# One mixture-of-experts kernel on one core: expert weights ordered by expert, their low halves all on VectorE, and eight fixed-expert blocks with stationary second-layer weights

## The diff under test

- The order of the 24 tiles is by pairs of experts: the W1 of a pair, then four tiles of W2 (two for each expert); the four tiles of W3 come behind the third pair. To this end the second layer's weights lie by expert (`w2_all`).
- All 24 low halves are made on VectorE. Fifteen hang on the attention's "s" pieces, at every sixth from piece 11 on (their high halves at every sixth from piece 8), three in the second sequence's tail, one just before the blocks and five in blocks 0 to 4. POOL makes none; it only issues the loads, four batches of them between the dispatches.
- The first eight blocks are experts 0 to 7 (`LEAD = E`); four of them are gathered by product (`BY_PRODUCT`), the next four loaded. In these eight blocks the second layer has its weights stationary: 48 products of 128 columns (`second_fixed`) with the output hidden unit by row, so that GELU reads it directly; there is neither `copy_z` nor `transpose_z`.
- In the remaining fifteen blocks `third_layer(i - 1)` stands ahead of `transpose_z(i)`.
- `block_table` moves from ahead of the first `split_1` into block 0, behind `split_1(2)`.

The diff, cut to its core:

```diff
-LEAD = 3
+LEAD = E
+BY_PRODUCT = 4
-NB = (2 * B * S + E * (P - 1) + LEAD) // P
+NB = 2 * B * S // P + E - 1
+PAIR_TILES = 1 + HC
+W3_AT = 3 * PAIR_TILES
...
-        sparse = 9
-        high_at = [14 + 7 * n if n < sparse else 73 + 2 * (n - sparse) for n in range(W_EARLY)]
-        low_at = [v + (4 if n < sparse else 2) for n, v in enumerate(high_at)]
+        in_units = W3_AT
+        high_at = [8 + 6 * n for n in range(in_units)]
+        low_at = [v + 3 for v in high_at]
+        in_tail = {("on", B - 1, 0): in_units, ("aT", B - 1): in_units + 1, ("route", B - 1): in_units + 2}
+        in_blocks = {0: W3_AT + HC, 1: W3_AT + HC + 1, 2: W3_AT + HC + 2, 3: W3_AT + HC + 3, 4: W3_AT + HC + 4}
...
 # POOL
-            for n in range(W_TILES - W_RING):
-                if n in POOL_LOW:
-                    low_part(n)
-                load_weights(n + W_RING)
+            by_count = [W_RING + lows_before(("count", 0)), W_RING + in_units + len(in_tail)]
+            for n in range(W_RING, by_count[0]):
+                load_weights(n)
...
             for k in range(2):
                 dispatch(0, k, slot0, x0_d, sent0)
+            for n in range(by_count[0], min(by_count[1], W_TILES)):
+                load_weights(n)
...
 # ScalarE
             for i in range(NB):
+                if i in in_blocks:
+                    high_part(in_blocks[i])
+                if i < LEAD:
+                    gelu2(i, of[i])
...
 # TensorE
+            def second_fixed(i):
+                s = i % 2
+                low_made(pe, w2_tile(i))
+                pe.wait_ge(h1_ready, i + 1)
+                if i >= 2:
+                    pe.wait_ge(gelu2_done, i - 1)
+                for m in range(HC):
+                    for k in range(HC):
+                        at_col = (i * HC + k) * HID + m * P
+                        for n, (wq, hq) in enumerate(PRODUCTS):
+                            ins = mm(bank(3 + s)[:, m * P:(m + 1) * P], w2_all[wq][:, at_col:at_col + P],
+                                     h1[:, s, hq, k * P:(k + 1) * P],
+                                     start=(k == 0 and n == 0), stop=(k == HC - 1 and n == len(PRODUCTS) - 1))
+                ins.then_inc(mm2_done, 1)
...
-                transpose_z(i)
...
                 if i:
                     third_layer(i - 1, of[i - 1])
+                if i >= LEAD:
+                    transpose_z(i)
...
 # VectorE
             copy_lead(1)
-            block_table()
             split_1(0)
             copy_lead(2)
-            low_part(W_EARLY)
             split_1(1)
-            for n in range(W_EARLY + 1, W_TILES - 2):
-                low_part(n)
+            mark_x(3)
+            low_part(in_units + len(in_tail))
...
+                else:
+                    split_2(i)
+                    if i:
+                        result(i - 1, of[i - 1])
+                if i + 3 < BY_PRODUCT:
+                    copy_lead(i + 3)
...
+                if i == 0:
+                    block_table()
+                if i in in_blocks:
+                    low_part(in_blocks[i])
```

More of the change, by code:

```diff
@@ L70 @@
 PREPARED = 5
-POOL_LOW = tuple(n for n in range(24) if n % 2 == 1 and n < 20 or n >= 22)
 ROW_B1, ROW_B2, ROW_FC, ROW_QK, ROW_UK, ROW_PROJ, ROW_UV, ROW_ET, ROW_IMG = (
@@ L139, in build @@
                 sb(n, [P, P], F32, pre)[:, :] for n in ("lw", "sq", "uk", "uv", "ukT", "uvT"))
-        w2_sb = [[sb(f"w2_sb{k}{q}", [P, E * HID], F16) for q in range(2)] for k in range(HC)]
+        w2_all = [sb(f"w2_sb{q}", [P, E * HC * HID], F16) for q in range(2)]
+        w2_sb = [[w2_all[q][:, k * E * HID:(k + 1) * E * HID] for q in range(2)] for k in range(HC)]
         zeros = w2_sb[HC - 1][1]
@@ L415, in w_tile @@
         def w_tile(n):
[L417 to L425, removed]
@@ new lines, in w_tile @@
+            two, part_no = divmod(n if n < W3_AT else n - HC, PAIR_TILES)
+            if part_no == 0:
+                return (W1[2 * two:2 * two + 2].rearrange("e p n -> p e n"),
+                        [t[:, 2 * two * HID:(2 * two + 2) * HID] for t in w1_all])
+            e, half = 2 * two + (part_no - 1) // 2, (part_no - 1) % 2
+            at_col = (e * HC + 2 * half) * HID
+            return (W2[e, 2 * half * P:2 * (half + 1) * P, :].rearrange("(k p) n -> p k n", p=P),
+                    [t[:, at_col:at_col + 2 * HID] for t in w2_all])
@@ L443, in build, with lows_before @@
+        def lows_before(piece):
+            at = schedule.index(piece)
+            return sum(1 for p in schedule[:at] if p[0] == "s" and s_index(*p[1:]) in low_at)
         block = ctx.enter_context(nc.Block())
@@ L695, in _ @@
                 dispatch(1, k, slot0, x0_d, sent0)
-            for n in POOL_LOW:
-                if n >= W_TILES - W_RING:
-                    low_part(n)
+            for n in range(by_count[1], W_TILES):
+                load_weights(n)
             for i in range(NB):
@@ L811, in _ @@
             act.wait_ge(pv_done, groups * KC)
-            act.wait_ge(a_done, a_at[("on", B - 1, R - 1)] + 1)
-            for n in range(W_EARLY, W_TILES):
+            for n in range(in_units, in_units + len(in_tail) + 1):
                 high_part(n)
@@ L1409, in _ @@
                 if kind == "s":
-                    if s_index(*arg) in low_at and low_at.index(s_index(*arg)) not in POOL_LOW:
+                    if s_index(*arg) in low_at:
                         low_part(low_at.index(s_index(*arg)))
@@ L1420, in _ @@
                     continue
+                if piece in in_tail:
+                    low_part(in_tail[piece])
                 dve.wait_ge(a_done, a_at[piece] + 1)
```

163 lines of the change are left out of this document (89 added, 74 removed).

## The program it belongs to

```python
a = attention(x)                 # 16 heads of 8, causal, one image key/value in front, projection
scores = a @ expert_tokens.T     # 8 experts, top 2 per token, each with weight 1/2
for i in range(8):               # a token goes through its two experts
    h = gelu(a @ W1[i] + b1[i])  # 128 -> 512
    h = gelu(h @ W2[i] + b2[i])  # 512 -> 512
    y = h @ W3[i] + b3[i]        # 512 -> 128
x = x + sum of y * w
x = x + second_layer(x)          # a modulation, then a capacity-limited top-2 expert layer
```

## The kernel as it stood

| | us |
|---|---|
| median of three runs | 419.63 (418.81 to 421.4) |
| span of the profiled execution | 431.4 |
| busy in it: PE, DVE, ACT, POOL | 311.5, 271.2, 183.2, 163.2 |

### Its profile

How to read it: one execution, slowest core, us unless ns; L and a number is a source line. 1 busy time by engine, 2 the same in 40 slices (tenths; PEclk the granted TensorE clock), 3 DMA queues, 4 the chain that set the end, 5 groups by cost and what they waited for, 6 DMA issues and landing times.

```text
span 431.4 us, 7928 instructions
## 1 busy us (share of the span) xinstructions
PE 311.5 (72%) x2495; PEld 190.2 (44%) x2495; DVE 271.2 (63%) x709; ACT 183.2 (42%) x406; POOL 163.2 (38%) x185
## 2 busy tenths in 40 slices
PE   1757599999876748544999999999925275786820
PEld 1553244444343213343566666666515243564710
DVE  3587768888857233569777677767665854544513
ACT  7340147766434663402444454455382206335602
POOL 8203004134311999768055222322330472054560
PEclk9966989999998858655999999999985775696975
DMA  5689913434110456411356111010002013111114
GB/s 191 230 211 277 403 72 92 138 92 140 52 49 5 153 186 196 140 44 57 97 183 210 33 33 26 27 32 21 14 21 97 25 50 84 36 47 37 32 40 147
DMA packets 23237, 43.31 MB, mean 100 GB/s; under 512 B 3661, under 2 KB 13612, under 8 KB 23070
## 3 DMA queue, kind: packets, MB, share of 16 engines
q0 software_dynamic: 8336, 26.47, 18.9%
q1 hardware_dynamic: 13758, 13.64, 11.8%
q10 hardware_dynamic: 1104, 2.70, 1.8%
HBM read 27.25 MB, written 15.30 MB: 99 GB/s over the span
## 4 chain that ended last, share of the span: by engine, by line
PE 51%; DVE 20%; issue 8%; DMA 7%; POOL 5%; ACT 5%; another core or an unknown queue 1%; SPq 1%; ACTq 1%; POOLq 0%; DVEq 0%
PE pair L1115 14%; PE bank L1239 4%; PE bank L1012 4%; PE bank L1125 3%; PE bank L1136 3%; PE pair L970 3%; PE pair L1103 3%; DVE mA L1427 3%; PE bank L990 3%; POOL w_sb L663 2%; DMA back<-y_rows 2%; PE pair L1227 2%; POOL y_rows L733 2%; DMA y_rows<-y_sb,id_now 2%; PE bank L1004 2%
## 5 line engine op out<-in xcount | busy, mean ns | idle before, releaser
L1115 PE MATMUL pair<-w_sb,h 128*128 x276 | 64.7, 385 | 6.2 <-DVE h L1550 6.2
L1427 DVE TENSOR_REDUCE mA<-pair 128x2 f32<-128x256 f32 (+3 forms) x64 | 50.8, 821 | 16.6 <-PE pair L972 15.8
L820 ACT ACTIVATE h<-pair,cols 128x128 f32<-128x128 f32 x92 | 26.2, 368 | 79.2 <-PE pair L1103 55.9
L808 ACT ACTIVATE p_ring<-bank 128x512 f32<-128x512 f32 (+1 forms) x88 | 45.4, 563 | 32.6 <-PE bank L993 32.6
L656 POOL DMA_DIRECT2D w_ring<-in_L_ffn_W_dram x24 | 18.3, 765 | 97.4 <-DVE w_sb L1368 76.3
L717 POOL DMA_INDIRECT y_rows<-y_sb,id_now x21 | 25.0, 1190 | 70.5 <-DVE y_sb L1571 68.0
L990 PE MATMUL bank<-qr,kr 128*128 128x512 bf16 (+3 forms) x128 | 36.3, 328 | 8.8 <-ACT p_ring L808 8.6
L684 POOL DMA_INDIRECT x_slots<-sent,slot x32 | 31.8, 994 | 28.6 <-DVE slot L1670 17.1
L1115 PEld LDWEIGHTS pair<-w_sb,h 128*128 128x128 f16 x276 | 25.8, 99 | 36.3 <-issue 8.4
L970 PE MATMUL pair<-kr,qr 128*128 128x128 bf16 (+3 forms) x128 | 33.7, 320 | 7.2 <-DVE mA L1427 6.2
L820 ACT ACTIVATE h<-bank,cols 128x128 f32<-128x128 f32 x92 | 26.6, 392 | 7.2 <-PE bank L1125 7.2
(11 more groups left out here) (298 smaller groups left out, 653.2 us busy)
## 6 DMA issues: line engine op xcount, KB each, us to landing
w_ring<-in_L_ffn_W_dram POOLq DMA_DIRECT2D x24, 512.0 KB, 4.5
x_slots<-w_sb POOLq DMA_DIRECT2D x2, 2064.0 KB, 19.9
fc_sb<-in_L_ffn_c_fc_dram POOLq DMA_DIRECT2D x4, 512.0 KB
cp_sb<-in_L_ffn_c_proj_dram POOLq DMA_DIRECT2D x4, 512.0 KB
back<-y_rows SPq DMA_DIRECT2D x8, 256.0 KB, 3.3
kr<-k_rows SPq DMA_DIRECT2D x8, 204.0 KB
qr<-q_rows SPq DMA_DIRECT2D x8, 192.0 KB
x_slots<-w_sb ACTq DMA_DIRECT2D x1, 1290.0 KB, 7.2
```

The lines of the kernel that those rows point to most:

```text
L808: act.activation(p_ring[:, w % P_RING, 0:width], bank(4 + v % 3)[:, 0:width], ACT.Exp).then_inc(exp_done, 1)
L820: ins = act.activation(to[:, c * P:(c + 1) * P], got[:, c * P:(c + 1) * P], ACT.Gelu, bias=cols[:, bass.ds(e * HC + (bias_row + c), 1)], s ...
L1115: ins = mm(bank(3), h1[:, s, hq, k * P:(k + 1) * P], w2_sb[k][wq][:, bass.ds(e * HID, HID)], start=(k == 0 and n == 0), stop=(k == HC - 1 ...
L1427: dve.tensor_reduce(mA[:, b, t, g * G + 2 * hp:g * G + 2 * hp + 2], got[:, :, 0:(t + 1) * P], AX_X, ALU.max).then_inc(a_used, 1)
```

## Timing with the edit

New time over old: 0.943, so faster.

The changed kernel takes 396.5 us (median of 4; before, beside it, 419.2). The ratio is 0.943, 95% interval 0.937 to 0.949: 5.7% faster, 23 us less. Forecast were 403.5 us and a range of 396 to 414; 0.943 of the 419.6 on which the forecast stood is 395.6, just under its low end.

What follows compares the result with a forecast made beforehand. Each stage had its own limit: POOL's low halves in groups 6 and 7, VectorE's chain at the blocks' start, TensorE in the loop. Terms summed to -16.5 us on the profiled 431.4, less 11.8 gave 403.1, stated 403.5; range 396 to 414.

Steps and rivals of the forecast that it cites:

- 4.7 of handing over: Attention groups 6 and 7: 4.7 us for ScalarE and TensorE handing over through three banks, added to 16.8, making 21.5.
- Attention before the first slot cast: Groups 1 to 5 and `tail(0)`: added low halves on VectorE cost +1.5 us in each of the two places.
- Groups 6 and 7: Last 24 "s" pieces of attention: stretch falls from 33.3 to about 21.5 us, -11.5 us, bounds 8 to 15.5 gained.
- Loads behind the dispatches: POOL's tile loads moved behind the dispatches: cost nothing, the first batch hidden by 5 us.
- Tail of sequence 1: Second sequence's tail: low half 15 waits for a late high half, +0.8 us; low halves 16 and 17 cost nothing.
- Start of the blocks: Count to block 7's second layer: 49 us instead of 56.4, table at 3.2, 3 for a pause; -7 us, bounds 1 to 10 gained.
- The other blocks: Fifteen later blocks: third layer fills TensorE's 0.18 us wait for z's copy, 0.12 each, -1.8 us, bounds 0 and 2.7.
- (b): Fixed blocks' runs of 48 products: weight loads not hidden, +2 us a block, 419.5 us, no change; chance 0.08.
- (c): Fixed blocks: TensorE cannot keep up its instruction stream, four pauses of 7 us make +28, 431 us; chance 0.06.
- (a): Last groups' clock stays 0.70 and VectorE binds the first groups, +3.5 and +4.5 us, 411.5 us; chance 0.19 with (e).
- (e): Groups 6 and 7: ScalarE still waits for tiles, now for POOL behind the dispatch, 410 us; chance 0.19 with (a).
- (d): Everything at its good bound: no pause at the start, groups overlapped, halves hidden, -22 to -24 us, 397 us; chance 0.15.

Runs made afterwards that it cites:

- the fillers: Changed kernel with the block table ahead of block 0's split, plus extra unread matmuls in TensorE's waits of the tail and before block 0: 388.0 us, ratio 0.920.
- the early table: Changed kernel with the block table made on VectorE ahead of block 0's split, where it stood before: 394.2 us, ratio 0.942.
- the kernel before again: Kernel before, no edit, run for a second profile: 420.6 us, ratio 1.001.

## Review

### Why the prediction was right, and where it fell short

The sign, the places of the gain and the end of both rivals on TensorE's stream hold; three terms of the sum were too small and one too optimistic. By the profiles the sum was -16.5 and the measured difference -24.1 us. The term that is most off is "4.7 of handing over" in groups 6 and 7 (3.5 us), next "0.18 us for the copy of z" in the other blocks (3.0 us), next the start of the blocks (2.2 us); the tail went 2.7 us the other way.

**Attention before the first slot cast**: +1.5 and +1.5 forecast, +2.9 measured. Group period 11.65, inside 11.4 to 12.3: the halves in the groups cost nothing, and the +1.5 for them was not needed. In the second pair of profiles 1.1 us stand ahead of the first mark of the groups already, and 1.9 behind the last, in `tail(0)`: two low halves of 1.2 us are in the chain by then (one at 120.95 us), nearer the upper bound of 2.4 us than the 1.5 taken.

**Groups 6 and 7**: -11.5 forecast, -15.0 measured, near the good bound. The step that failed is "4.7 of handing over": ScalarE's 13.5 and TensorE's 15.0 us overlap in 16.8, with 1.8 us of TensorE's idle. The 16.8 us in the sum are ScalarE's own work as the rows gave it; its busy time in the stretch measured 13.5, so that the stretch came out at the same 16.8 is a coincidence. Its other premise, TensorE at full clock once the pauses go, held. The reading of what bound the stretch was half wrong: it named POOL's low half, and the runs put 10 to 13 us on the cadence and 2 to 5 on the engine. The forecast survived because the change mends both.

**Loads behind the dispatches**: cost at nothing, "hidden by 5 us". They are in the chain (151.62, 4.82 us), and ScalarE's high half, which waited 0.61 us for its tile, begins 0.08 us after the start of the last copy of `o_sb`. The 5 us were counted to the end of a stretch of 21.5 us, and it is 4.7 shorter. They cost nearly nothing, by luck; cover that is counted in a stage must be counted again when another term shortens it.

**Tail of sequence 1**: +0.8 forecast, +3.5 measured. The low halves cost what was said or less: from the last copy of `o_sb` to the first reciprocal 2.3 us instead of 1.6. The rest is the clock, 0.60 against 0.85 in the second profile before (0.72 in the first), which the forecast didn't ask about; 2.9 us came back with the fillers. It falls 3.7 us into the tail here, and 7 and 11 us into it in the two profiles before. Why so much earlier isn't shown.

**Start of the blocks**: -7 forecast, -9.2 measured. The table takes 2.85 us (3.2 forecast), but the 5 us lost beside POOL in the profile before are lost in any case, as the second profile shows. The 3 us for a pause that might come again were not wanted; without them the forecast was 46.2 us, and 45.8 were measured. That closeness is luck, made of two errors. Block 3's second layer ends 26.5 us after the slot cast in the second profile (29.2 forecast), and the four blocks behind it take 4.84 us each (4.25). There the waits for landed rows stand, shown with the early table above; in the first profile they are 1.84 us on VectorE (206.52) and 0.88 us on TensorE for block 7's x, which took 7.40 us to come (201.43). The prediction asked only after the x of blocks 4 and 5, and set the first scatter at nothing; that is the step that failed in this term. `second_fixed` at 2.68 us lies just under 2.7 to 2.9. The fixed blocks are bound by TensorE at 4.13 us, not by VectorE's 4.4, once the table is out of the way. That the stationary form is worth nothing there while halves are made is refuted: in the stage it is worth 4.3 us, and 3.8 with the table early.

**The other blocks**: -1.8 forecast, -4.6 over 13 of them. This is the largest miss in proportion. The step that failed is "0.18 us for the copy of z": I read the one wait that the row shows and gave a part of it, 0.12, to the order. The period fell by 0.32 us, as two experiments show with the order alone (4.8 and 6.8 us). A part of the rest could be read in the earlier trace rows from the starts: 223.35 to 224.09 is 0.74 for a third layer that takes 0.67.

**Rivals.** (b) and (c) fall with 56 ns a product in every run of 48 and no pause among them; the pauses belong to single executions. (a) and (e) fall with a clock of 1.00 and 16.8 us. (d), at 397, is what the time came to, but only in part by its mechanism: the groups overlapped, but the halves were not hidden in `tail(0)`, the pause was missing before as well, and 4.6 us came from the order of the other blocks, which (d) doesn't have. The Trainium skill's figures ("TensorE: Matmul & The Clock Gate", Back-to-back issue gap), 81 ns at 128 columns and 131 at 512, fit no row of the changed kernel either: 56 ns, and 2.59 us for twelve, 216 ns. Another section of the same page (Wait — 56ns, not 53.3ns?) has 55.6 and 215.7 ns from start to start at full clock; with that this trace agrees, and it was the one to weigh.

### What to carry to other kernels

In a loop bound by one engine, compare the starts of its groups with their number of instructions times one's own length; a busy share of 99% hid 0.32 us in every block of 4.8. Before blaming the engine at the head of the chain, ask how many extra instructions the stage's own engine was given: in a stage where ScalarE and TensorE hand over to each other, each copy of 1.06 us put into ScalarE's queue cost about 0.9. When a cost is set at nothing because something covers it, follow the queue behind it to its last user: here a low half 3 us later came back as waits for a scatter a few blocks on. And when a change moves work out of a stage, look at the clock of the next: here it took back 3 us of 15.

### What the hardware showed that I had not expected

TensorE's clock was 1.00 through groups 6 and 7 and stood at its lower level, half of that, from about 161 us on in the tail, where TensorE worked for 9.9 of 19.0 us; with idle matmuls in the waits, busy for 14.5 of 16.1 us, it stayed at 1.00, and single products went from 2.06 to 1.10 us and from 1.86 to 1.04. Work that nobody reads gave 2.9 us in this stage, and the medians of the whole kernel lie 6.3 us apart, 1.6% of the time. The clock in the tail also goes with its length where nothing was filled: 15.5 us at 0.85, 16.5 at 0.72, 17.9 at 0.59 in three profiles of the old tail.

POOL's arithmetic stretches a VectorE instruction that runs beside it from 0.42 to 2.34 us and from 1.22 to 3.14, and POOL's own from 2.12 to 2.99. It doesn't matter how small the VectorE step is: 184 numbers took 2.16 us, and 0.34 without POOL. The Trainium skill ("SBUF — State Buffer", SBUF: two separate sides) says that GpSimd and a VectorE step with two SBUF inputs, or in a mode that uses two ports, take a shared pair of ports as an exclusive lock for a whole instruction, and the other waits. The rows agree, down to endings 0.2 us apart. In the rows of the kernel before again the two engines end in turn: POOL's cast at 200.75 us, VectorE's split at 201.30, POOL's subtraction at 203.27, and VectorE's half, 1.22 us alone, at 204.36, 1.1 us after it.
